# Decayed attention: turns and values two pairs of quarters behind the scores

## The edit

TensorE and ScalarE take the turns, copies and values of pair k-2 in step k, where it was pair k-1, with one step more at the end, and in another order inside a step: first a turn, then the next scores, then the values of the quarter before, and so on. The sums get a ring of six buffers; the exponentials move to another part of the arena to make room. The steps at which the chains of group 1 and of batches 0 to 2 are listed change on all engines, and with them the order in which those chains take the two spare banks. The residual of batch 2 moves from the experts' layer to the end of this stage. No arithmetic is changed.

```diff
@@ -79,7 +79,8 @@
             "g_act": [("g_oT", 1), ("g_xT", 1), ("g_v2T", 1), ("g_th", 2), ("g_abs", 1), ("g_sinp", 1), ("g_cosp", 1)],
             "g_dve": [("g_x3", 1), ("g_ve", 1), ("g_eq", 1), ("g_z", 1), ("g_q", 1), ("g_kx", 4), ("g_vb", 1), ("g_s1", 1),
                       ("g_s2", 1), ("g_amp3", 1), ("g_arg", 1), ("g_csin", 1), ("g_ccos", 1)],
-            "g_pool": [("g_rstd", 1), ("g_t2", 1), ("g_t1", 1), ("g_t3", 1), ("g_mixed", 1), ("g_shift", 1),
+            "g_ln_pool": [("g_rstd", 1)],
+            "g_pool": [("g_t2", 1), ("g_t1", 1), ("g_t3", 1), ("g_mixed", 1), ("g_shift", 1),
                        ("g_xbo", 1)],
             "t_pe": [("t_ot", 1), ("t_o2t", 1), ("t_proj", 1)],
             "tx_pe": [("t_xt", 1)],
@@ -1609,6 +1610,7 @@
         GROUPED = ((0, 3), (3, 4))
         PAIRS = 2 * B
         AT_L1A = 16640
+        SUMS = 6
 
         def carve_at(first, sizes):
             at_, got = first, []
@@ -1618,8 +1620,9 @@
             assert at_ <= Q_AT
             return got
 
-        (q2T, eq2T, kx, ekx, v2T, s_sum, p2, p2T, e_dec, mix9, raw2, amp_w, o2_all, o2_T, vb_n, sup_a, sup_b) = carve_at(AT_L1A, [512, 512, 2048, 2048, 512, 2048, 2048, 1024, 1024, B * H * 9, 512, 1024, 512, 512, 512,
+        (q2T, eq2T, kx, ekx, v2T, s_sum, p2T, e_dec, mix9, raw2, amp_w, o2_all, o2_T, vb_n, sup_a, sup_b) = carve_at(AT_L1A, [512, 512, 2048, 2048, 512, SUMS * BANK, 1024, 1024, B * H * 9, 512, 1024, 512, 512, 512,
                                512, 512])
+        p2 = arena[:, Q_AT + 4 * Q_WORDS:Q_AT + 4 * Q_WORDS + 4 * BANK]
         xT2_w = arena[:, UNITS * KEYS:UNITS * KEYS + 1024]
         kx_v, ekx_v = (t_.rearrange("p (b h k) -> p b h k", b=B, h=4) for t_ in (kx, ekx))
         mix_v = mix9.rearrange("p (b h e) -> p b h e", b=B, h=H)
@@ -1636,9 +1639,9 @@
 
 
         MISC = (5, 7)
-        MISC_ORDER = [("g_ot", 1), ("g_y", 1), ("g_xt", 1), ("t_ot", 0), ("g_v", 1), ("g_proj", 1), ("t_o2t", 0),
-                      ("t_proj", 0), ("g_sup", 1), ("t_ot", 1), ("t_o2t", 1), ("t_proj", 1),
-                      ("t_ot", 2), ("t_xt", 0), ("t_o2t", 2), ("t_xt", 1), ("d_aff", 0), ("t_proj", 2),
+        MISC_ORDER = [("g_ot", 1), ("g_y", 1), ("g_xt", 1), ("g_v", 1), ("g_proj", 1), ("t_ot", 0), ("g_sup", 1),
+                      ("t_o2t", 0), ("t_proj", 0), ("t_ot", 1), ("t_o2t", 1), ("t_proj", 1), ("t_ot", 2), ("t_xt", 0),
+                      ("t_o2t", 2), ("t_proj", 2), ("t_xt", 1), ("d_aff", 0),
                       ("d_gate_t", 0), ("d_b2", 0), ("t_ot", 3), ("t_o2t", 3), ("t_xt", 2), ("t_proj", 3), ("t_xt", 3),
                       ("d_aff", 1), ("d_gate_t", 1), ("d_b2", 1)]
         MISC_READ = {"g_ot": ("g_oT", 1), "g_y": ("g_x3", 1),
@@ -1866,42 +1869,34 @@
             m.then_inc(line("d_b2"), 1)
 
         def l1a_pe(pe):
+
             e_scores_pe(pe, 0)
             s_scores_pe(pe, 0)
             pe.wait_ge(sem("pv_copied"), ALL_UNITS)
             for j in range(4):
                 pe.matmul(bank(V_AT_BANK, 128, 128 * j), zeros, zeros, start=True, stop=True)
             g_turn_out_pe(pe, 1)
-            for k in range(PAIRS + 1):
+            for k in range(PAIRS + 2):
+                if k >= 2:
+                    turn_p_pe(pe, 2 * k - 4)
                 if k + 1 < PAIRS:
                     e_scores_pe(pe, k + 1)
                 if 0 < k < PAIRS:
                     s_scores_pe(pe, k)
-                if k > 0:
-                    turn_p_pe(pe, 2 * k - 2)
+                if k >= 3:
+                    values2_pe(pe, 2 * k - 5)
+                if k in (5, 7, 9):
+                    t_turn_norm_pe(pe, (k - 5) // 2)
                 if k == 0:
                     g_out_pe(pe, 1)
+                if k >= 2:
+                    turn_p_pe(pe, 2 * k - 3)
                 if k == 2:
                     g_turn_pe(pe, 1)
-                if k == 4:
-                    t_turn_norm_pe(pe, 0)
-                if k == 6:
-                    t_turn_norm_pe(pe, 1)
-                if k == 8:
-                    t_turn_norm_pe(pe, 2)
-                if k > 0:
-                    turn_p_pe(pe, 2 * k - 1)
-                if k == 3:
-                    t_turn_out_pe(pe, 0)
-                if k == 5:
-                    t_turn_out_pe(pe, 1)
-                if k == 6:
-                    t_project_pe(pe, 1)
-                if k == 7:
-                    t_turn_out_pe(pe, 2)
-                if k > 0:
-                    values2_pe(pe, 2 * k - 2)
-                    values2_pe(pe, 2 * k - 1)
+                if k in (4, 6, 8):
+                    t_turn_out_pe(pe, (k - 4) // 2)
+                if k >= 2:
+                    values2_pe(pe, 2 * k - 4)
                 if k == 3:
                     g_values_turned_pe(pe, 1)
                     g_project_pe(pe, 1, "eq")
@@ -1911,13 +1906,14 @@
                     g_project_pe(pe, 1, "k")
                     g_values_pe(pe, 1)
                 if k == 4:
-                    t_project_pe(pe, 0)
                     g_sup_pe(pe, 1)
-                if k == 7:
+                if k in (5, 7, 9):
+                    t_project_pe(pe, (k - 5) // 2)
+                if k == 8:
                     t_turn_x_pe(pe, 0)
+            values2_pe(pe, 2 * PAIRS - 1)
             t_turn_x_pe(pe, 1)
             d_aff_pe(pe, 0)
-            t_project_pe(pe, 2)
 
 
         def g_out_act(act, g):
@@ -1963,7 +1959,7 @@
         def exps2_act(act, n):
             act.wait_ge(sem("c_sub"), n + 1)
             after(act, "c_pt", n - 3)
-            act.activation(p2[:, (n % 4) * BANK:(n % 4 + 1) * BANK], s_sum[:, (n % 4) * BANK:(n % 4 + 1) * BANK], ACT.Exp
+            act.activation(p2[:, (n % 4) * BANK:(n % 4 + 1) * BANK], s_sum[:, (n % SUMS) * BANK:(n % SUMS + 1) * BANK], ACT.Exp
                            ).then_inc(sem("c_exp"), 1)
 
         def turned_p_act(act, n):
@@ -1989,29 +1985,30 @@
         def l1a_act(act):
             g_sin_act(act, 0)
             g_out_act(act, 1)
-            for k in range(1, PAIRS + 1):
-                if k in (3, 5, 7):
-                    t_raw_act(act, (k - 3) // 2)
-                exps2_act(act, 2 * k - 2)
-                exps2_act(act, 2 * k - 1)
+            for k in range(1, PAIRS + 2):
+                if k >= 2:
+                    turned_p_act(act, 2 * k - 4)
+                if k <= PAIRS:
+                    exps2_act(act, 2 * k - 2)
+                if k in (4, 6, 8):
+                    t_raw_act(act, (k - 4) // 2)
+                if k in (5, 7, 9):
+                    t_norm_act(act, (k - 5) // 2)
+                if k == 4:
+                    g_ekeys_act(act, 1)
+                if k >= 2:
+                    turned_p_act(act, 2 * k - 3)
+                if k <= PAIRS:
+                    exps2_act(act, 2 * k - 1)
                 if k == 2:
                     g_turned_act(act, 1)
-                if k == 4:
-                    t_norm_act(act, 0)
-                if k == 6:
-                    g_sin_act(act, 1)
-                if k == 6:
-                    t_norm_act(act, 1)
-                if k == 8:
-                    t_norm_act(act, 2)
-                turned_p_act(act, 2 * k - 2)
-                turned_p_act(act, 2 * k - 1)
                 if k == 3:
                     g_values_act(act, 1)
-                    g_ekeys_act(act, 1)
                 if k == 4:
                     g_tanh_act(act, 1)
-                if k == 7:
+                if k == 5:
+                    g_sin_act(act, 1)
+                if k == 8:
                     t_x_act(act, 0)
             t_raw_act(act, 3)
             t_x_act(act, 1)
@@ -2121,15 +2118,15 @@
             for n in (2 * k, 2 * k + 1):
                 v.wait_ge(sem("c_s"), n + 1)
                 v.wait_ge(sem("c_dec"), n + 1)
-                after(v, "c_exp", n - 3)
-                v.tensor_tensor(s_sum[:, (n % 4) * BANK:(n % 4 + 1) * BANK], bank(S_AT + n % 2),
+                after(v, "c_exp", n - SUMS + 1)
+                v.tensor_tensor(s_sum[:, (n % SUMS) * BANK:(n % SUMS + 1) * BANK], bank(S_AT + n % 2),
                                 e_dec[:, (n % 2) * BANK:(n % 2 + 1) * BANK], ALU.add).then_inc(sem("c_sum"), 1)
 
         def maxima_dve(v, k):
             for n in (2 * k, 2 * k + 1):
                 v.wait_ge(sem("c_sum"), n + 1)
                 after(v, "c_sub", n - 7)
-                v.tensor_reduce(neg_max2[:, 4 * (n % 8):4 * (n % 8) + 4], b3(s_sum[:, (n % 4) * BANK:(n % 4 + 1) * BANK]),
+                v.tensor_reduce(neg_max2[:, 4 * (n % 8):4 * (n % 8) + 4], b3(s_sum[:, (n % SUMS) * BANK:(n % SUMS + 1) * BANK]),
                                 AX.X, ALU.max, negate=True).then_inc(sem("c_max"), 1)
 
         def t_norm_dve(v, b):
@@ -2187,44 +2184,47 @@
                 sums_dve(v, k)
                 if k == 0:
                     g_coefs_dve(v, 0)
+                if k == 5:
+                    g_sup_dve(v, 1)
+                    g_angles_dve(v, 1)
+                if k == 6:
```

(38 more changed lines are left out.)

## The computation

```python
q, k, v = (heads(hs @ W.T + b) for W, b in ((Wq, bq), (Wk, bk), (Wv, bv)))
scores = einsum('bhqd,bhkd->bhqk', q, k) / sqrt(8)
decay = exp(-0.1 * abs(pos[:, None] - pos[None, :]))
esc = einsum('bhqd,bhkd->bhqk', eq, ek) / sqrt(8) * decay
attn = softmax(scores + 0.5 * esc, axis=-1)
amps, phases = sigmoid(hs @ amp_w.T + amp_b), tanh(hs @ ph_w.T + ph_b) * pi
sup = einsum('bhsd,hod->bhso', v, mix_w) + mix_b
mixed = v + 0.3 * a * cos(p) * sup + 0.3 * a * sin(p) * roll(sup, 1, axis=-1)
out = einsum('bhqk,bhkd->bhqd', attn, mixed) @ Wo.T + bo
res = hs + out
x = x + layernorm(res) * ln_g + ln_b     # then the experts' layer on x
```

## The kernel as it stood

| | |
|---|---|
| median of three runs | 478.97 us (478.97 to 479.83) |
| the profiled execution's own time | 479.17 us |
| its span | 477.3 us |
| busy, share of the span | PE 82%, DVE 67%, ACT 54%, POOL 24% |

### Profiler output for the unedited kernel

One profiled execution on the slowest core, in us unless ns is written; L12 is line 12 of the kernel. 1 busy time (PEld: TensorE's weight loads), 2 busy tenths in 40 slices (PEclk: granted clock), 3 DMA queues, 4 the chain that ended last, 5 costly groups with the idle time before them and its releaser, 6 DMA issues. The chain is left out here.

```text
span 477.3 us, 11617 instructions
## 1 busy us (share of the span) xinstructions
PE 389.8 (82%) x4682; PEld 258.1 (54%) x4682; DVE 319.5 (67%) x761; ACT 255.6 (54%) x423; POOL 112.8 (24%) x193
## 2 busy tenths in 40 slices
PE   2989788766678888999989988989747657998997
PEld 1676656562335445555555555556424324698896
DVE  4647374767787889999999899865754674433322
ACT  2356253260136667877877788886423544344342
POOL 3134736191520210110000000010271264111000
PEclk9999889995559989999999999999958785699999
DMA  8997655718831433445444444333200000000000
GB/s 251 364 323 186 230 144 164 249 46 260 191 92 33 97 98 77 103 121 115 107 99 126 114 98 98 91 89 91 88 1 0 2 0 2 0 2 1 12 1 11
DMA packets 31093, 49.83 MB, mean 104 GB/s; under 512 B 6480, under 2 KB 20120, under 8 KB 29144
## 3 DMA queue, kind: packets, MB, share of 16 engines
q1 hardware_dynamic: 30480, 48.84, 36.5%
q10 hardware_dynamic: 432, 0.20, 0.3%
q0 software_dynamic: 128, 0.06, 0.1%
HBM read 36.97 MB, written 12.12 MB: 103 GB/s over the span
## 5 line engine op out<-in xcount | busy, mean ns | idle before, releaser
L1487 DVE TENSOR_REDUCE tC<-ps 128x1 f32<-128x512 f32 x256 | 161.0, 684 | 24.2 <-PE ps L1268 23.9
L1466 ACT ACTIVATE arena<-ps 128x1024 f32<-128x1024 f32 x128 | 129.7, 1024 | 37.4 <-PE ps L1297 34.3
L1314 PE MATMUL ps<-arena 128*9 128x128 f32 x2048 | 81.6, 278 | 6.5 <-ACT arena L1466 5.9
L1268 PE MATMUL ps<-arena 64*128 64x512 bf16 x256 | 67.4, 413 | 2.5 <-DVE tC L1487 2.4
L1297 PE MATMUL ps<-arena 64*128 64x128 bf16 x1024 | 57.1, 220 | 0.3 <-DVE arena L821 0.3
L1314 PEld LDWEIGHTS ps<-arena 128*9 128x9 f32 x2048 | 43.7, 90 | 23.0 <-ACT arena L1466 11.5
L1297 PEld LDWEIGHTS ps<-arena 64*128 64x128 bf16 x1024 | 40.7, 95 | 13.3 <-issue 2.0
L2405 ACT ACTIVATE arena<-ps,EC 128x256 f32<-128x256 f32 x64 | 26.3, 471 | 27.9 <-PE ps L2357 27.8
L1268 PEld LDWEIGHTS ps<-arena 64*128 64x128 bf16 x256 | 18.0, 94 | 37.9 <-issue 20.9
L1597 POOL TENSOR_TENSOR tC<-tC 128x4 bf16<-128x4 f32 x16 | 3.4, 211 | 139.2 <-DVE tC L1491 139.2
L2472 DVE SCALAR_TENSOR_TENSOR xN<-ps,small,xN 128x128 f32<-128x128 f32 x32 | 9.8, 347 | 37.1 <-PE ps L2374 37.1
(11 more groups left out here) (275 smaller groups left out, 578.0 us busy)
## 6 DMA issues: line engine op xcount, KB each, us to landing
k_parts_d<-arena SPq DMA_DIRECT2D x4, 1536.0 KB, 7.2
arena<-k_parts_d SPq DMA_DIRECT2D x32, 192.0 KB
v_units<-arena SPq DMA_DIRECT2D x4, 1152.0 KB, 9.9
arena<-v_units SPq DMA_DIRECT2D x16, 288.0 KB, 6.6
arena<-in_ctx_t SPq DMA_DIRECT2D x8, 512.0 KB, 6.4
arena<-in_ctx SPq DMA_DIRECT2D x8, 512.0 KB, 8.7
arena<-k_parts_d SPq DMA_DIRECT2D x32, 128.0 KB
arena<-in_w SPq DMA_DIRECT2D x16, 256.0 KB, 3.6
```

The lines of the kernel that those rows point to most:

```text
L1268: pe.matmul(bank(ring_bank("chunk", c)), q_of(n, 0)[rows, g_, :], k_slot[u][rows, g_, k_ * BANK:(k_ + 1) * BANK], start=True, stop=True).t ...
L1314: m = pe.matmul(ps[32 * h_:32 * h_ + PV_COLS, 6 * BANK:6 * BANK + 128], v_slot[u][:, kt * HQ * PV_COLS + h_ * PV_COLS:kt * HQ * PV_COLS + ...
L1466: act.activation(p_ring[k2 % 4], ps[:, 2 * BANK * (k2 % 2):2 * BANK * (k2 % 2) + 2 * BANK], ACT.Exp).then_inc(sem("exp1"), 1)
L1487: v.tensor_reduce(chunk_max[n % 2][:, at:at + 1], bank(ring_bank("chunk", c)), AX.X, ALU.max, negate=True).then_inc(sem("max_taken"), 1)
```

## On the chip

The kernel now needs 4.0% less time.

| | before | changed |
|---|---|---|
| median | 479.23 us (478.97 to 479.83, 4 runs) | 459.62 us (458.54 to 463.07, 4 runs) |
| the profiled execution: its time, its span | 479.17 us, 477.3 us | 458.54 us, 456.7 us |

The ratio is 0.960, with a 95% interval of 0.955 to 0.965: 19.6 us faster, where 12 us were forecast.

What follows compares the result with a forecast made beforehand. The prediction took the round trip of a pair, not any engine's work, to bound the attention stage. Seven steps 16 us shorter, less 3 to 4 us given back, made about 12 us: 467.5 us, between 461.5 and 474.5.

Steps and rivals of the forecast that it cites:

- the seven steps of the stretch: Attention stage, first to eighth pair's sums: 54.8 us before, forecast at 39 us, 16 us less.
- the 3 to 4 us that the end of the stage was to give back: Last sums to experts' input, 12.8 us before: one more step of turns and values and batch 1's norms add 3 to 4 us.
- the experts' layer, put at no change: The layer behind the attention stage was forecast to keep its length.
- the round trip of a pair: Attention stage: said to bound it, no engine's work does; VectorE waits 12.2 us for scores, steps average 7.8 us.
- a lag of two pairs removes the wait: Attention stage: the exponentials that TensorE needs are then a whole step old, so VectorE's 12.2 us wait for scores goes.
- the group's projections and the batch's norms: Attention stage: one step with the late group's projections and keys put at 8 us, one with a batch's norms at 6.
- the late group's chain: Attention stage, slower case: this might keep steps near 7.8 us, the extra step added on top, about 483 us; slower: 0.05.
- the copies through the single bank: Attention stage, slower case's other possible cause: steps stay near 7.8 us, extra step on top, about 483 us; slower: 0.05.
- The step of 4.5 us that I took for the best case: Attention stage before, pair 5 to pair 6: took only 4.5 us, said to be with the same work on a pair.
- TensorE's clock is the unsure term: TensorE: four transposes take 1.12 us at the lower clock, 0.66 at the higher; a denser list should hold the higher.
- The 6 us of a step that were forecast for a low clock: Attention stage: if the higher clock doesn't hold, TensorE's own step is about 6 us and half of the gain goes.
- 16 - 4 = 12 us: Whole kernel: 16 us gained in the seven steps, 3 to 4 us given back behind them, about 12 us off.

## Looking back

### Why the prediction was wrong in size

The main cause of the 19.6 us is this: TensorE and ScalarE no longer have work in front of the next scores that waits for the newest pair or for the late group (group 1). So VectorE, which before had 34.2 us of work in the 54.8 us from the first to the eighth pair's sums ("the stretch" below), now does 31.9 us of it in 33.7 us. Its wait for scores fell from 12.2 to 1.4 us. The direction and this mechanism were as forecast; the sizes were not. Three terms of the sum failed: the seven steps of the stretch, put at 39 us, took 33.7 us; the 3 to 4 us that the end of the stage was to give back were 0.6 us; and the experts' layer, put at no change, became 2.8 us shorter.

- **That the round trip of a pair (from its sums over GpSimd, ScalarE and TensorE to the next scores) bounds the stage, and not an engine's work: right for the kernel before.** With lag and order put back to the old ones and the rest as changed, VectorE waited 10.8 us for scores, the stretch took 46.4 us and the kernel 471.97 us. In the changed kernel VectorE's work is the bound: it is busy for 95% of the stretch.
- **That a lag of two pairs removes the wait: too simple.** With the lag of two pairs but the old order inside a step, the stretch took 42.5 us, only 3.9 us less than with a lag of one. A lag in TensorE's list is mostly void while ScalarE's list has the copy of the older turn behind the exponentials of the newest pair: TensorE's next turn needs the bank that the copy empties, and the scores stand behind that turn. With those exponentials put ahead of the copies again on ScalarE, and nothing else, the stretch grew from 33.7 to 40.8 us. The Trainium skill, in "PSUM — Partial Sum Buffer", section "Engine vs sequencer instructions", says that the queues of ScalarE, VectorE and GpSimd are strictly first in, first out; the trace agrees: with the old order, a copy whose input was ready at 350.1 us started at 351.97 us, behind two exponentials and another copy. The new order with a lag of one pair was not run, so what the lag is worth beside the order stays open.
- **The other chains were left out as a source of gain.** I had put down the group's projections and the batch's norms as costs that stay. The late group's norm at its old place costs 4.9 us alone: TensorE then stands 4.2 us in front of the group's turn. Without lag and order, the changed places of the chains and the ring of six together still gave 54.8 - 46.4 = 8.4 us. The parts don't add up one by one, since a wait that one part removes can uncover another. The prediction had named the late group's chain and the copies through the single bank only as what might keep the steps long; put back singly, these two cost 4.9 and 7.2 us.
- **The seven steps at 39 us, five of them at 5 us, one at 8 and one at 6: the term that was mis-sized most.** Measured: 33.7 us. The step with the late group's projections took 5.68 us and not 8, the five short ones 22.2 us together and not 25, the last 5.80 us. The trace of before held a better number than a guess around one short step: VectorE's busy time in the stretch, 34.2 us, of which the change moved some 2.3 us behind the last sums. The step of 4.5 us that I took for the best case had 4.45 us of VectorE work in it, part of a batch's norm among it; it was no round trip at all. That step, and then the late group's step in the changed kernel (length, then busy us of PE, PEld, DVE):

```profile
380.10:384.59 4.49, 3.27 (x36) 1.65 (x35) 4.45 (x12) 1.19 (x2) 0.33 (x1) 1.00 0.00 0
```

```profile
356.50:362.18 5.68, 5.35 (x58) 3.41 (x50) 5.68 (x14) 3.82 (x8) 3.85 (x4) 1.00 0.00 0
```

- **That one more step of turns and values and batch 1's norms give back 3 to 4 us: measured 0.6 us.** Before, batch 1's norm was done by 402.8 us, and TensorE turned it only at 406.5 us, behind the last pair's turns and values. Afterwards it was done at 388.45 us and turned at 388.75 us. The new step lies beside that chain, not in front of it. The two ends in the trace of before:

```profile
402.45 0.38 DVE L2180 TENSOR_SCALAR arena<-xhN,tC 128x128 f32<-128x128 f32 x1
```

```profile
406.49 0.47 PE L1842 MATMUL ps<-K,xhN 128*128 128x128 f32 x1
```

and of the changed kernel:

```profile
388.07 0.38 DVE L2177 TENSOR_SCALAR arena<-xhN,tC 128x128 f32<-128x128 f32 x1
```

```profile
388.75 0.33 PE L1845 MATMUL ps<-K,xhN 128*128 128x128 f32 x1
```

- **That the experts' layer keeps its length: it became 2.8 us shorter, all of it in its opening, up to the first result added up.** Most of that goes with TensorE's clock: with the same list in the opening it took 8.1 us in three kernels at a granted clock of 1.00, 9.78 us in one at 0.83 and 10.36 us in one at 0.77; before it took 10.85 us at 0.75. At 0.77 batch 2's projection and residual, put back into the opening, made it 10.66 us, only 0.3 us more. Before, two products of the projection stood ahead of the experts' first eight on TensorE; VectorE, which had the residual there, waited 2.0 us for TensorE behind it, so its list was not what held the opening. The clocks were met, not set by a run. Before, and then changed:

```profile
408.53 0.78 PE L1836 MATMUL ps<-W,arena 128*128 128x128 f32 x2
409.10 3.62 PE L2357 MATMUL ps<-arena 128*128 128x256 f32 x8
```

```profile
390.35 1.96 PE L2357 MATMUL ps<-arena 128*128 128x256 f32 x8
```

- **That TensorE's clock is the unsure term of the stretch: it rose, as hoped, from 0.73 to 0.90, but isn't the cause.** With idle products put into the old lists the clock was 0.93 and the stretch still 51.6 us. The 6 us of a step that were forecast for a low clock rest on no row; with lag and order put back TensorE was busy for 35.0 us of the stretch at a granted clock of 0.67, 5.0 us a step.

So 16 - 4 = 12 us were forecast; 21.2 - 0.6 + 2.8 us were gained, less 2.7 us by which the stage began later in that one profile. That start varies from profile to profile by up to 4.3 us with the same work ahead, and what moves it was not looked into; a total of one execution is no sharper than that. That the ring needs six buffers was not tried by itself.

### What to carry to other kernels

A software lag has to hold in every engine's list that the chain goes through: look in each list for work on the newest item standing ahead of work on an older one, above all for copies that free a bank. To size what such a change can give, take the busy time of the busiest engine in that stretch, less what the change moves out of it, as the floor and ask which waits will be left, and treat the side chains that share the lists as part of the gain. Read the end of a stage for what already stood idle there: an added step costs only what doesn't fit into that gap.

### What the runs showed of the hardware

VectorE's normalisations from one buffer to another took three times as long when GpSimd's subtractions ran beside them. In the changed kernel, VectorE and then GpSimd (whose spans are rough):

```profile
380.32 1.06 DVE L2174 TENSOR_SCALAR xhN<-xN,mv,tC 128x128 f32<-128x128 f32 x1
381.41 0.96 DVE L2177 TENSOR_SCALAR arena<-xhN,tC 128x128 f32<-128x128 f32 x1
```

```profile
380.26 2.03 POOL L2228 TENSOR_TENSOR arena<-arena 128x512 f32<-128x512 f32 x2
```

Before, the same two ran with GpSimd idle:

```profile
397.25 0.34 DVE L2177 TENSOR_SCALAR xhN<-xN,mv,tC 128x128 f32<-128x128 f32 x1
397.63 0.29 DVE L2180 TENSOR_SCALAR arena<-xhN,tC 128x128 f32<-128x128 f32 x1
```

Each of the two ended within 0.1 us of the end of one of GpSimd's two subtractions, by even halves of their 2.03 us: 1.06 + 0.96 us against 0.34 + 0.29 us, 1.4 us more, in the changed kernel's tail. It repeats. Four more kernels of this study, in which the same two operations meet the same subtractions, show 1.06 us and 0.96 or 0.97 us. In the one with the exponentials ahead of the copies, the first started 0.34 us into the subtraction and took 0.78 us:

```profile
383.13 0.78 DVE L2173 TENSOR_SCALAR xhN<-xN,mv,tC 128x128 f32<-128x128 f32 x1
```

Beside GpSimd operations of 0.46 us (batch 1) they took 0.48 and 0.38 us, before and after. The Trainium skill, in "SBUF — State Buffer", section "Who interferes with whom", says that such a scalar operation of VectorE can take a port that it shares with GpSimd, and that the later of the two then waits for the whole instruction of the other. The trace agrees in that each of VectorE's operations lasts until GpSimd's ends; that the port is the reason was not tested by a run.

TensorE's granted clock differed between kernels with the same list in the opening of the experts' layer, 0.77, 0.83 and 1.00; the same eight products took 3.76, 3.47 and 1.96 us. In the changed kernel TensorE had worked without a wait from 382.50 to 389.19 us before it stood 0.62 us and the opening began. With a lag of one pair (0.77) it had stood 1.86 us up to 403.21 us, then worked for 0.7 us and stood 0.47 us. That these waits are what decided the clock was not tested.
